# Eight instead of ten tiles of a turn picked on TensorE, twenty instead of eighteen gathered

## The edit

PICKS goes from 10 to 8. By the constants worked out from it, PBANKS goes from 5 to 4 and EBANKS from 3 to 4; the width PK of a one-hot block goes from 1280 to 1024; a turn gathers 20 tiles instead of 18, and their groups, before 5, 5, 5 and 3 tiles starting at 10, 15, 20 and 25, are 5, 5, 5 and 5 starting at 8, 13, 18 and 23. With four groups in four banks no two groups of a turn share a bank. The first store of a turn takes 18 tiles instead of 20, the second 10 instead of 8.

```
-PICKS = 10
+PICKS = 8
 PBANKS = PICKS // 2
 EBANKS = 8 - PBANKS
 PK = PICKS * P
```

## The program it belongs to

```
def _egnn_conv(x, src, dst, edge_attr, W_msg, W_edge, W_root, b):
    msg = x[src] @ W_msg + edge_attr @ W_edge
    agg = jax.ops.segment_max(msg, dst, num_segments=x.shape[0])
    agg = jnp.where(jnp.isneginf(agg), 0.0, agg)
    return agg + x @ W_root + b
...
c1 = jax.nn.leaky_relu(_egnn_conv(X, src, dst, edge_attr, W1_msg, W1_edge, W1_root, b1))
c2 = jax.nn.leaky_relu(_egnn_conv(c1, src, dst, edge_attr, W2_msg, W2_edge, W2_root, b2))
```

## Baseline

| | |
|---|---|
| median of 3 runs (lowest to highest) | 2683.69 us (2678.96 to 2688.45) |
| the profiled execution's own time | 2684.2 us |
| its span | 2682.4 us |
| busy, share of the span: PE | 2122.4 us, 79% |
| PE weight loads (overlap PE) | 1863.8 us, 69% |
| VectorE (DVE) | 1628.5 us, 61% |
| GpSimd (POOL) | 1230.9 us, 46% |
| ScalarE (ACT) | 892.0 us, 33% |
| picks on PE, line 1568 | 7000 products, from 1649.7 to 2581.9 us |
| gathers on POOL, line 1356 | 504, 497.8 us busy |

### One profiled run, no edit

The page is one execution under the profiler, slowest core; times in us unless marked ns, Lnnn a source line. Parts: engine busy times, 40 slices in busy tenths (PEclk is TensorE's granted clock), DMA queues, the critical chain, the costliest instruction groups (busy, mean ns, idle before and its releaser), DMA issues. The chain is left out here.

```text
span 2682.4 us, 56161 instructions
## 1 busy us (share of the span) xinstructions
PE 2122.4 (79%) x21375; PEld 1863.8 (69%) x21375; DVE 1628.5 (61%) x4667; ACT 892.0 (33%) x1205; POOL 1230.9 (46%) x973
## 2 busy tenths in 40 slices
PE   4394559999999999997885995888886578888860
PEld 4232249999999999997883434777776467777760
DVE  7898975555555555565664006667666346666656
ACT  0394510000000000001210005788775067788720
POOL 0450047777877787700000002656664336656641
PEclk9995569999999999998997996999999679999975
DMA  3494013223322232210004942333433024433321
GB/s 124 135 386 155 1 13 29 21 21 29 30 20 23 27 29 21 20 29 13 1 1 185 356 155 71 110 108 114 134 118 97 23 79 128 130 109 114 118 86 29
DMA packets 150939, 227.56 MB, mean 85 GB/s; under 512 B 87649, under 2 KB 109825, under 8 KB 147106
## 3 DMA queue, kind: packets, MB, share of 16 engines
q1 hardware_dynamic: 70706, 186.06, 19.2%
q0 software_dynamic: 74688, 28.51, 11.2%
q10 hardware_dynamic: 5296, 9.72, 1.2%
HBM read 123.37 MB, written 100.84 MB: 84 GB/s over the span
## 5 line engine op out<-in xcount | busy, mean ns | idle before, releaser
L585 PE MATMUL ps<-parts,at 128*128 128x192 f16 x11250 | 959.5, 249 | 52.2 <-DVEq L684 23.5
L585 PEld LDWEIGHTS ps<-parts,at 128*128 128x128 f16 x11250 | 946.4, 99 | 59.8 <-issue 54.3
L1568 PE MATMUL ps<-yparts,source_onehots_c 128*128 128x192 f16 x7000 | 683.8, 255 | 129.4 <-issue 98.2
L1356 POOL DMA_INDIRECT messages_c<-y_table,srci_sb x504 | 497.8, 988 | 583.7 <-DMA y_table<-ytab 267.1
L1568 PEld LDWEIGHTS ps<-yparts,source_onehots_c 128*128 128x128 f16 x7000 | 596.2, 101 | 202.2 <-issue 150.8
L626 POOL DMA_INDIRECT weight_matrix<-w,place x392 | 613.2, 1564 | 171.1 <-issue 90.7
L1384 ACT ACTIVATE source_gaps_c<-sources_spread_c,unshift 128x1280 f16<-128x1280 f16 x224 | 306.1, 1367 | 24.4 <-DMA sources_spread_c<-sources_by_tile 7.8
L705 DVE SCALAR_TENSOR_TENSOR t<-ps,coef,g 128x96 f32<-128x96 f32 x400 | 127.1, 318 | 279.2 <-PE ps L585 227.9
L1387 ACT ACTIVATE source_onehots_c<-source_gaps_c 128x1280 f16<-128x1280 f16 x224 | 284.9, 1272 | 7.1
L654 ACT ACTIVATE ea_limbs<-ea_in,ea_scale 128x392 f16<-128x392 f32 x32 | 20.0, 624 | 794.5 <-DMA ea_in<-in_eaT 769.3
L1438 DVE TENSOR_SCALAR source_onehots_c<-sources_spread_c,shift 128x1280 f16<-128x1280 f16 x476 | 261.7, 558 | 19.6 <-remote 10.0
(11 more groups left out here) (360 smaller groups left out, 1501.6 us busy)
## 6 DMA issues: line engine op xcount, KB each, us to landing
weight_matrix<-blank SPq DMA_DIRECT2D x27, 1600.0 KB, 20.1
weights<-weight_matrix SPq DMA_DIRECT2D x27, 1600.0 KB, 9.9
run_max<-messages_c SPq DMA_DIRECT2D x28, 960.0 KB
ea_c<-edge_limbs SPq DMA_DIRECT2D x28, 896.0 KB
edge_limbs<-ea_limbs SPq DMA_DIRECT2D x128, 98.0 KB
run_max<-messages_c SPq DMA_DIRECT2D x28, 384.0 KB
sources_spread_c<-sources_by_tile ACTq DMA_DIRECT2D x28, 320.0 KB
messages_c<-y_table,srci_sb POOLq DMA_INDIRECT x504
```

Source lines behind the costliest of these rows:

```text
L585: mm = nc.tensor.matmul(m.ps[:, bank, 0:2 * D], m.at[:, s, blk * P:(blk + 1) * P], parts[:, s, :], start=(s == 0), stop=(s == NB - 1))
L1356: nc.gpsimd.indirect_dma_start(msg[:, k % 2, j, :], None, d.yt, bass.IndirectOffsetOnAxis(m.srci[:, k * TURN + j:k * TURN + j + 1], 0)).th ...
L1568: mm = nc.tensor.matmul(m.ps[:, i // 2, at:at + 2 * D], hot[:, b, i * P:(i + 1) * P], parts[:, b, :], start=(b == 0 and i % 2 == 0), stop= ...
```

## Timing with the edit

The kernel now needs 2.0% more time.

The kernel became slower: 2738.65 us (median of 8 executions, 2736.07 to 2740.37) against 2684.99 us of the kernel before beside it, a ratio of 1.0202 [1.0191, 1.0214]; one of the eight executions of the kernel before was a slow one, 2861.93 us, and the ratio leaves it out. The predicted 2600 us, and the whole range up to 2645 us, were missed on the other side.

A forecast was written before the change was run, and what follows sets the result against it. The prediction took GpSimd's issue of 20 gathers to bound a turn, at 26.0 us instead of 28.9. Saving 2.9 us in each of 28 turns, 81 us, gave 2684 - 81, about 2600 us, 8 times in 10 between 2562 and 2645.

The forecast's parts named there:

- The work went the way it was said to go: In a convolution turn: TensorE loses 4.8 us, ScalarE about 4 us, VectorE about 2 us; only GpSimd's work grows.
- GpSimd's own work would fill the turn: In a convolution turn: the pace passes from TensorE to GpSimd's issue of 20 gathers, 25.7 us.
- the price of a gather: On GpSimd in a turn: 986 ns each plus 0.30 us before the next; 18 need 23.1 us, 20 need 25.7.
- TensorE sets the pace of a turn: In convolution turns before the change: TensorE busy 86 of 100 us, turn about 28.9 us; afterwards TensorE alone about 24 us.
- 0.3 us of waiting a turn: On GpSimd in a turn: a little waiting on top of 25.7 us of gathers, making say 26.0 us.
- Picks come sooner: In a turn: the larger part of GpSimd's wait ahead of gathers ends with a pick, so the wait shrinks.
- The rival that was named: In a turn: stores freeing message buffers keep GpSimd's waits at 5.8 us; turn 31.5 us, kernel about 2757 us; slower given 0.08.
- The chance given to a slower kernel: For the whole kernel: 0.08 for slower, against 0.88 for faster and 0.04 for within 0.3%.

## Review

### Why the prediction was wrong

The main cause: the change gives the two convolutions 56 more gathers, and each lengthens its turn by about 1.5 us, 82 us in all, while the 1400 picks taken out, with their one-hots, give back only about 27 us, of the 134 us of TensorE's busy time that they were worked out to fill. What is left is a loss of 54 us (1.0202). The price of a gather was measured from both sides: two gathers a turn added to the kernel before, into a buffer that nobody reads, made it 82 us longer (1.0304), 1.46 us for each of 56; two gathers a turn left out of the changed kernel, 48 in all, made that 75 us shorter (0.9924), 1.56 us each, and faster than the kernel before. The 27 us are the distance from the first of these runs to the changed kernel, so that the sum comes out is no further proof.

**What held.** The work went the way it was said to go. A pair of one-hot steps on ScalarE fell from 2638 to 2209 ns, VectorE's block from 556 to 505 ns. TensorE's busy time fell, though by 67 us and not by 134, as the picks that remained fill 108 ns of busy time each instead of 96 (138.3 us for 1285 against 150.1 us for 1560). And a turn's length does follow its gathers: turns of 20 took 31.0 us and turns of 18 took 28.1 to 28.8 us, one gather every 1.54 to 1.63 us in every version whose gathers wait for picks, whatever TensorE had to do beside it. But not for the reason given, that GpSimd's own work would fill the turn: it was busy only 61 to 63 of 100 us.

**The step that failed** is the price of a gather, with the statement it rests on, that TensorE sets the pace of a turn and would be free to run it in 24 us. A gather was priced at what GpSimd alone needs, 0.99 us and 0.30 us before the next, so 20 of them at 25.7 us, with 0.3 us of waiting a turn. Their own time came out so, 25.4 us of a turn of 31.0; the waiting was 5.6 us, as long as before the change (28.8 less 23.1), and that is the term that was mis-sized. The forecast took the two engines as independent, and the runs point to their not being so: TensorE's picks and its signals are slow while gathers are under way. That was seen most plainly when GpSimd no longer waited for picks and issued the 20 gathers of a turn in a row. While their packets moved, TensorE started 1.9 products a us, from 2.3 us after the last 11.0, and its idle time had no releaser in the profile. Since the gathers are paced by the picks, slow picks hold the next gather in turn. So in 200 us of the changed kernel GpSimd stood 44.5 us until a pick and TensorE 45.7 us until nothing that the profile names, and neither engine was full.

**"Picks come sooner"** was the reason for taking that path. There were fewer to wait for, but TensorE stood idle ahead of them twice as long, 51.2 us in 200 instead of 25.8. About half of that, 4.8 us of a turn instead of 2.4, stands ahead of a turn's first block, which waits through ScalarE for TensorE's own late signals. The sign was there before the change: 22.9 of those 25.8 us were "issue", on an engine that was read as full because it was busy 86 of 100 us. Idle time to which the profile gives no cause, on the engine that is to speed up, was the row to ask about.

**The rival that was named** (GpSimd's waits stay at 5.8 us a turn, so a turn takes 31.5 us and the kernel 2757 us) came near in size: the waits did stay, at 5.6 us, with turns of 31.0 to 31.4 us and 2738.65 us in all. Its reason was another, so that part is luck: it blamed stores that free the buffers, but most of GpSimd's waiting still ended with a pick. The chance given to a slower kernel, 0.08, was far too low for the only term of the sum that grew.

**What was ruled out.** It is not the bytes: with the last two gathers of a turn cut to 4 bytes a row the time was that of the change (1.0191). It is mostly not the number of TensorE's signals: half of them, and a closing signal seen about 2.5 instead of 4.8 us after its product, brought half a per cent (1.0151), as the idle time only moved to other places. The low clock alone doesn't explain it: the clock fell from 0.95 and 0.98 to 0.86 and 0.85 in this stretch, a mix of the two levels (1.2 and 2.4 GHz) with more of the lower, while TensorE was more idle; added products brought it back to 0.93 and 0.91, and the kernel took longer still (1.0268), and with two gathers a turn left out the changed kernel took less time than the kernel before, though at a clock of 0.90 and 0.91. What the clock costs by itself no run shows. And taking out the wait of gathers for picks gains nothing: without it the kernel took 3029.01 us (1.1238). As the gathers then come bunched, what that wait costs in the paced kernel stays unmeasured.

**What stays open.** That TensorE slows while gathers are under way is shown where they are bunched; that the same thing makes up the 1.5 us in the kernel whose gathers wait for picks is argued from its late signals and its idle time between products, and not shown by itself. By which part of the chip TensorE is held is not shown. Nor do the runs show why the price in the paced kernel is so close to a gather's whole interval of 1.54 to 1.63 us. The Trainium skill, page "SBUF — State Buffer", section "Who interferes with whom", says of SBUF's ports that TensorE and ScalarE never wait on anyone and that DMA traffic never contends with a compute engine. The 4-byte gathers, which cost what whole rows do, agree with that. But TensorE's fall to 1.9 products a us shows that it can be held all the same while gathers move, and here the measurement decides.

### What to carry to other kernels

Price an instruction by what one more of it does to the loop, by adding two that feed nothing to the kernel as it is, and not by its own duration on its own engine. An engine that is busy 86% of a stretch, with most of the rest "issue", may be held by something that the profile has no name for, or by a wait that the code has and the profile doesn't show; before work is moved from it to another engine, cut the trace into stretches with and without that other engine's instructions and compare the rates. Where two engines pace each other, as here, a loop can keep its interval when one of them is relieved, so look for the instruction whose interval stays the same, and count how many of it a turn has.

### What the runs showed of the hardware

A gather of 128 rows keeps GpSimd for 0.96 to 0.99 us on average, and cutting two of a turn's 20 to 4 bytes a row brought nothing. The Trainium skill, page "DMA: Bandwidth & Descriptors", section "SWDGE vs HWDGE vs iDMA", has the descriptors of DMAs issued from GpSimd made in software on GpSimd itself. A cost that goes with the number of gathers and not with their bytes doesn't speak against that; no run here separates the making of the descriptors from the moving of the packets.

That TensorE falls from 11.0 to 1.9 products a us while packets of bunched gathers move was not expected, and it doesn't hold for every indirect DMA of GpSimd. In an earlier stage of the kernel before, GpSimd scatters single values of 4 bytes to DRAM, 128 in each DMA, and has them added there (1548 ns each). Windows of that stage:

```profile
700.00:800.00 100.00, 100.00 (x1208) 99.85 (x1207) 58.11 (x196) 2.50 (x4) 79.26 (x51) 0.99 0.31 26
```

GpSimd is busy 79 of 100 us there, more than in any 100 us of the convolutions shown, and TensorE starts 1208 products without a gap at a clock of 0.99. Gathers into SBUF against adding scatters into DRAM, or TensorE's stream of picks with its waits and signals against a plainer one, may make the difference; neither was tried.
